# Moving the edge bias and the record moves of a graph kernel to other phases, with 16 piece slots per chain

### What does this kernel compute?

```python
# L0: two GCN convolutions
agg = segment_sum(h[src] * norm[:, None], dst, num_segments=n)
# L1: GAT, four heads
e = leaky_relu(a_src[src] + a_dst[dst], 0.2)
m = segment_max(e, dst, num_segments=N)
e = exp(e - m[dst])
# L2: attention, eight heads; edge_length has one number per edge
attn = einsum('ehd,ehd->eh', q[row], k[col]) / sqrt(HD)
edge_bias = silu(edge_length @ We1.T + be1) @ We2.T + be2     # (E, 1) -> (E, 128) -> (E, 8)
attn = (attn + edge_bias) * cut
# L3: messages, segment_sum over dst
```

### Which lines change?

The bias leaves the phase of cells. In `maximum_phase` SyncE fetches the weights of eight columns between two quads, ScalarE computes two silus and keeps two units per step from step 6 on (adding the mask of padding as the bias operand of the activation), TensorE adds be2 by a product with a row of ones, and each unit is stored to `bias_dram` from a ring of four. The strips of the cells are still loaded by ScalarE. The adds over all of `big` and the spill in `prepare_phase` are gone. `Moves` runs on GpSimd in gcn1 (chunks 0 to 3) and gcn2 (chunks 4 to 8), without pacing. Each chain of pieces has 16 slots instead of 8. The folds use six banks instead of eight.

```diff
-    k.cells = k.acc[:, 4096:4096 + SUB * P].rearrange("p (r c) -> p r c", c=P)
+    k.cells = k.acc[:, 16 * P:16 * P + 2 * SUB * P].rearrange("p (c r x) -> p c r x", c=2, x=P)
...
 class Moves
-    def gpsimd(self, pool, pace):
-        k = self.k
+        at = (self.lo + c) * CHUNK
+        pool.dma_start(self.k.moved[c % 4], self.blocks[:, at:at + CHUNK, :]).then_inc(self.fetched[c % 4], 16)
+    def gpsimd(self, pool):
+        k, chunks = self.k, self.up - self.lo
...
-                pace(pool, t)
...
 cells_phase: store
-            eng.dma_start(k.cells_dram[bass.DynSlice(place, P, NB), :], k.cells[:, c * SIDE + m, :])\
-                .then_inc(stored[c][m // 4], 16)
+            eng.dma_start(k.cells_dram[bass.DynSlice(place, P, NB), :], k.cells[:, c, s * SIDE + m, :])\
+                .then_inc(stored[c][s][m // 4], 16)
...
 cells_phase: tensor
-                        if units:
-                            mix_step(j, s * U + b, first)
...
 cells_phase: vector, collect
-                            dve.wait_ge(stored[c][m // 4], j * 128 + s * 64)
+                            dve.wait_ge(stored[c][s][m // 4], j * 64)
...
-            dve.wait_ge(added, T // W)
-            lg = k.big[:, :].rearrange("p (t h) -> p t h", h=H2)
-            link(dve, dve.tensor_tensor(lg, lg, neg.unsqueeze(2).to_broadcast([P, T, H2]), ALU.add))
-            dve.tensor_tensor(lg, lg, k.be2[:, :].unsqueeze(1).to_broadcast([P, T, H2]), ALU.add)
...
 prepare_phase
-            sp.dma_start(k.bias_dram, k.big[:, :]).then_inc(spilled, 16)
...
 maximum_phase
+    UNITS, FEW, LEAD = T // 4, T // 8, 6
...
         @block.sync
+            def fetch(f):
+                if f >= 2:
+                    sp.wait_ge(hidden, 2 * (f - 1))
+                sp.dma_start(wide_w[:, f % 2, :], k.w_rows_dram[f * SIDE:(f + 1) * SIDE, :]
+                             .rearrange("t q -> (t q)").partition_broadcast(P)).then_inc(fetched[f % 2], 16)
+            fetch(0)
+            fetch(1)
             for z in range(AHEAD):
                 store_quad(k, sp, kept, z)
+                if z + 2 < FEW:
+                    fetch(z + 2)
...
         @block.scalar
+            def silu(n):
+                if n >= 2:
+                    act.wait_ge(mixed, n - 1)
+                act.activation(hid[:, n % 2, :], wide_w[:, n // 2 % 2, n % 2 * 4 * P:(n % 2 + 1) * 4 * P], ACT.Silu,
+                               bias=k.be1[:, 0:1], scale=k.we1[:, 0:1]).then_inc(hidden, 1)
+            def keep(n):
+                act.wait_ge(mixed, n + 1)
+                if n >= 4:
+                    act.wait_ge(stored[n % 4], n // 4 * 16)
+                for t in range(4):
+                    ins = act.activation(bias[:, n % 4, t * H2:(t + 1) * H2], mix[n % 2][:, t * H2:(t + 1) * H2],
+                                         ACT.Identity, bias=k.loc[:, 4 * n + t:4 * n + t + 1])
+                ins.then_inc(added, 1)
+                act.wait_ge(added, n + 1)
+                act.dma_start(k.bias_dram[:, n * 4 * H2:(n + 1) * 4 * H2], bias[:, n % 4, :]).then_inc(stored[n % 4], 16)
...
                     act.wait_ge(taken, (m - STRIPS + 1) * H1)
                 load(m)
+                f = m - LEAD
+                if 0 <= f < FEW:
+                    act.wait_ge(fetched[f % 2], 16 * (f // 2 + 1))
+                    silu(2 * f)
+                    silu(2 * f + 1)
+                if 1 <= f <= FEW:
+                    keep(2 * f - 2)
+                    keep(2 * f - 1)
...
         @block.tensor
+            def mix_unit(n):
+                pe.wait_ge(hidden, n + 1)
+                if n >= 2:
+                    pe.wait_ge(added, n - 1)
+                pe.matmul(mix[n % 2][:, 0:4 * H2], k.ones[0:1, :], level, start=True, stop=False, skip_group_check=True)
+                for t in range(4):
+                    ins = pe.matmul(mix[n % 2][:, t * H2:(t + 1) * H2], hid[:, n % 2, t * P:(t + 1) * P],
+                                    k.we2t[:, :], start=False, stop=True, skip_group_check=True)
+                ins.then_inc(mixed, 1)
...
 gather_phase
+        if chunks:
+            moves = Moves(k, *chunks)
+            @block.gpsimd
+            def _(pool):
+                moves.gpsimd(pool)
...
 build
-        run(gather_phase, "gcn1", k.h, k.strips, k.total)
+        run(gather_phase, "gcn1", k.h, k.strips, k.total, (0, CHUNKS // 2))
...
-        run(gather_phase, "gcn2", k.h, k.strips, k.total)
+        run(gather_phase, "gcn2", k.h, k.strips, k.total, (CHUNKS // 2, CHUNKS))
```

More of the change, by code:

```diff
@@ L255, in allocate @@
     k.pos = hh[0:EP, EC:2 * EC].bitcast(I32)
-    k.moved = [xx[:, m * CHUNK * UNIT * 4:(m + 1) * CHUNK * UNIT * 4].rearrange("p (j f) -> p j f", f=UNIT * 4)
+    k.moved = [room[:, m * CHUNK * UNIT * 4:(m + 1) * CHUNK * UNIT * 4].rearrange("p (j f) -> p j f", f=UNIT * 4)
                for m in range(4)]
-    k.move_to = [hh[:, m * CHUNK:(m + 1) * CHUNK].bitcast(I32) for m in range(4)]
+    k.move_to = [k.acc[:, NP + m * CHUNK:NP + (m + 1) * CHUNK].bitcast(I32) for m in range(4)]
     HOT = P * 2 * 8 // 2
@@ L267, in allocate @@
     k.cell_rows = k.big[:, 2 * T:2 * T + QJ * 2 * P].rearrange("p (j c) -> p j c", c=2 * P)
-    k.cells = k.acc[:, 4096:4096 + SUB * P].rearrange("p (r c) -> p r c", c=P)
-    k.addr_row = [k.acc[32:33, 2048:2048 + Q // 2].bitcast(I32), k.acc[64:65, 2048:2048 + Q // 2].bitcast(I32)]
-    k.addr_seam = k.acc[96:97, 2048:2049].bitcast(I32)
-    k.cell_seam = k.acc[:, 4096 + SUB * P:4096 + (SUB + 1) * P]
+    k.cells = k.acc[:, 16 * P:16 * P + 2 * SUB * P].rearrange("p (c r x) -> p c r x", c=2, x=P)
+    k.addr_row = [xx[32:33, 0:Q // 2].bitcast(I32), xx[64:65, 0:Q // 2].bitcast(I32)]
+    k.addr_seam = xx[96:97, 0:1].bitcast(I32)
+    k.cell_seam = k.acc[:, 16 * P + 2 * SUB * P:16 * P + (2 * SUB + 1) * P]
     k.strips = [k.big[:, m * HALF_NP:(m + 1) * HALF_NP] for m in range(4)]
@@ L897, with __init__ @@
     SETS = 3
-    def __init__(self, nc, k):
-        self.nc, self.k = nc, k
+    def __init__(self, k, lo, up):
+        self.k, self.lo, self.up = k, lo, up
         self.fetched = [k.sem(f"move_fetched{m}") for m in range(4)]
@@ L914, in fetch @@
                 self.landed(pool, r, (last - r + self.SETS - 1) // self.SETS)
-        pool.dma_start(self.k.moved[c % 4], self.blocks[:, c * CHUNK:(c + 1) * CHUNK, :]).then_inc(self.fetched[c % 4], 16)
-    def gpsimd(self, pool, pace):
-        k = self.k
+        at = (self.lo + c) * CHUNK
+        pool.dma_start(self.k.moved[c % 4], self.blocks[:, at:at + CHUNK, :]).then_inc(self.fetched[c % 4], 16)
+    def gpsimd(self, pool):
+        k, chunks = self.k, self.up - self.lo
         for c in range(2):
             self.fetch(pool, c)
-        for c in range(CHUNKS):
-            if c + 2 < CHUNKS:
+        for c in range(chunks):
+            if c + 2 < chunks:
                 self.fetch(pool, c + 2)
@@ L937, in gpsimd @@
         for r in range(self.SETS):
-            self.landed(pool, r, (MOVES // HALF - r + self.SETS - 1) // self.SETS)
+            self.landed(pool, r, (chunks * CHUNK // HALF - r + self.SETS - 1) // self.SETS)
 def rank_phase(nc, k):
@@ L975, in cells_phase @@
 def cells_phase(nc, k):
-    moves = Moves(nc, k)
     turned, copied, drained, listed, halved, sined, taken, staged = (k.sem("cut_" + s) for s in (
@@ L983, in cells_phase @@
     rowed = [k.sem(f"cut_rowed{r}") for r in range(4)]
[L984 to L987, removed]
+    gathered, mapped, kept, addressed, made, grown, joined = (k.sem("cell_" + n) for n in (
+        "gathered", "mapped", "kept", "addressed", "made", "grown", "joined"))
     celled = [k.sem("cell_up"), k.sem("cell_down")]
-    stored = [[k.sem(f"cell_stored{c}{b}") for b in range(2)] for c in range(2)]
+    stored = [[[k.sem(f"cell_stored{c}{s}{b}") for b in range(2)] for s in range(2)] for c in range(2)]
     seam_stored = k.sem("cell_seam_stored")
@@ L997, in cells_phase @@
     tiles = [(m, m * P, min(P, T - m * P)) for m in range(TILES)]
[L998 to L1003, removed]
     cell_bank = ((k.psum[0], k.psum[1]), (k.psum[6], k.psum[7]))
@@ L1006, in cells_phase @@
     rounds = [(j, min(4, QJ - 1 - j)) for j in range(0, QJ - 1, 4)] + [(QJ - 1, 1)]
-    both = T // (2 * SIDE)
     def store(eng, c, j, s):
@@ L1030, in _ @@
             cell_rows(pool)
[L1032 to L1035, removed]
         @block.sync
@@ L1064, in _ @@
                     .then_inc(addressed, 16)
[L1066 to L1070, removed]
-            sp.wait_ge(addressed, 48)
[L1072 to L1077, removed]
+            sp.wait_ge(addressed, 48)
+            with sp.Fori(0, CELL_TURNS) as j:
                 for s in range(2):
@@ L1080, in _ @@
             for c in range(2):
-                for b in range(2):
-                    sp.wait_ge(stored[c][b], 4 * 16 * 2 * CELL_TURNS)
+                for s in range(2):
+                    for b in range(2):
+                        sp.wait_ge(stored[c][s][b], 4 * 16 * CELL_TURNS)
```

(88 more changed lines are left out.)

### What does the profiler show before the change?

How to read it: one execution, slowest core, us unless ns; L and a number is a source line. 1 busy time by engine, 2 the same in 40 slices (tenths; PEclk the granted TensorE clock), 3 DMA queues, 4 the chain that set the end, 5 groups by cost and what they waited for, 6 DMA issues and landing times. The chain is left out here.

```text
span 11858.6 us, 183096 instructions
## 1 busy us (share of the span) xinstructions
PE 7046.0 (59%) x38485; PEld 5486.1 (46%) x38486; DVE 8063.0 (68%) x21893; ACT 2369.6 (20%) x6240; POOL 5619.7 (47%) x5516
## 2 busy tenths in 40 slices
PE   4899970066666637979400000677567777776398
PEld 4777760056666624545200000666455555555344
DVE  8999990168888892020599998888667777777601
ACT  0111110022222200010100000222145555555100
POOL 0677777622222200000077777777257777776000
PEclk9555555555555558989655555877679999999699
DMA  1000000056666656858366666888633333334176
GB/s 39 2 2 2 2 2 2 26 171 200 203 201 200 202 153 232 306 190 305 117 203 203 203 203 181 254 256 251 129 94 104 101 102 102 101 103 95 17 290 253
DMA packets 1113316, 1719.53 MB, mean 145 GB/s; under 512 B 250772, under 2 KB 814832, under 8 KB 1074864
## 3 DMA queue, kind: packets, MB, share of 16 engines
q1 hardware_dynamic: 565328, 1055.25, 26.5%
q0 software_dynamic: 204496, 358.11, 12.2%
q10 hardware_dynamic: 343056, 302.11, 8.6%
HBM read 1290.72 MB, written 424.01 MB: 145 GB/s over the span
## 5 line engine op out<-in xcount | busy, mean ns | idle before, releaser
L1458 POOL DMA_INDIRECT big<-tab_h,idx x1728 | 1959.9, 1134 | 2350.5 <-DMA tab_h<-asrc 1755.1
L2262 POOL DMA_INDIRECT big<-tab_kv,idx x1728 | 1674.6, 969 | 885.2 <-issue 468.8
L885 POOL DMA_INDIRECT by_src<-big,h x1568 | 1511.4, 964 | 495.6 <-issue 476.9
L1543 DVE SCALAR_TENSOR_TENSOR acc<-big,room,acc 128x1280 f32<-128x1280 f32 (+1 forms) x960 | 1378.8, 1514 | 21.2 <-DMA big<-cells 21.2
L1269 DVE SCALAR_TENSOR_TENSOR acc<-acc,h,banks 128x128 f32<-128x128 f32 x4094 | 1120.6, 343 | 262.2 <-DMA cells<-acc 260.7
L1807 DVE COPY acc<-banks 128x448 f32<-128x448 f32 x18 | 11.2, 625 | 1569.6 <-PE banks L1776 1568.0
L1776 PE MATMUL banks<-big,h 128*128 128x448 f32 x2744 | 1036.8, 541 | 17.4 <-DMA big<-cells 17.4
L934 POOL DMA_INDIRECT by_dst<-x,h x432 | 417.3, 966 | 1322.1 <-DVE room L398 724.3
L2337 PE MATMUL banks<-big,room 128*128 128x136 f32 x3456 | 635.4, 311 | 446.1 <-DVE acc L2434 444.1
L1666 PE MATMUL banks<-big 128*128 128x132 f32 x3456 | 683.0, 361 | 365.3 <-DVE acc L1691 362.4
L1527 PE MATMUL banks<-ident,acc 128*128 128x128 f32 x196 | 33.7, 348 | 1417.4 <-DVE acc L1543 1416.4
(11 more groups left out here) (476 smaller groups left out, 13244.4 us busy)
## 6 DMA issues: line engine op xcount, KB each, us to landing
big<-cells SPq DMA_DIRECT2D x262, 1568.0 KB, 6.3
cells<-acc SPq DMA_DIRECT2D x2049, 64.0 KB
cells<-acc ACTq DMA_DIRECT2D x2048, 64.0 KB
big<-cells ACTq DMA_DIRECT2D x196, 640.0 KB, 4.1
head_rows<-big SPq DMA_DIRECT2D x432, 264.0 KB, 2.1
big<-head_rows SPq DMA_DIRECT2D x216, 528.0 KB
acc<-w_rows SPq DMA_DIRECT2D x216, 512.0 KB
big<-loc_rows SPq DMA_DIRECT2D x216, 256.0 KB
```

What stands on the lines that cost most here:

```text
L885: pool.indirect_dma_start(k.by_src_dram, bass.IndirectOffsetOnAxis(k.pos[:, t:t + 1], axis=0), k.src_rec[:, t, :], None).then_inc(self.sca ...
L1458: pool.indirect_dma_start(k.stage[:, m % BODY, :], None, k.tab_h_dram, bass.IndirectOffsetOnAxis(k.idx[:, m:m + 1], axis=0)).then_inc(k.ga ...
L1543: ins = dve.scalar_tensor_tensor(mine, strip, k.small_asrc[:, src, h:h + 1], mine, ALU.min, ALU.max)
L2262: pool.indirect_dma_start(far[:, m % (G * RING), 0:2 * C], None, k.tab_kv_dram, bass.IndirectOffsetOnAxis(k.idx[:, m:m + 1], axis=0)).then ...
```

### What were the times without the change?

| | |
|---|---|
| time, median of 3 | 11,864.83 us (11,859.02 to 11,871.73) |
| profiled execution, its own time | 11,860.36 us |
| its span | 11,858.6 us |
| busy, of the span | PE 59%, PEld 46%, DVE 68%, ACT 20%, POOL 47% |

### Did it help?

The kernel now needs 2.8% less time.

The changed kernel takes 11,532.93 us (median of 4, 11,532.44 to 11,537.76), the kernel before 11,868.17 us beside it: ratio 0.972, interval 0.9703 to 0.9736, 335 us less. Forecast were 11,665 us.

The account below looks back on a forecast made before the run. VectorE was taken to bound the phase of cells, and the bias chain the maximum phase. Removals of 315 us, less 10 us for moves and 105 us for the bias, gave -200 us: 11,665 us, between 11,560 and 11,790 us.

Parts of the forecast that it names:

- the loop of the phase of cells: VectorE decides there; without bias and moves 216 of 256 half turns gain 1.23 us each, 266 us.
- The adds and the spill: Two closing adds over the logits go, 29 us; the 7 MB spill leaves the preparation, 20 us.
- The moves: On GpSimd in two products with TensorE busy throughout and DMA at 0.84; 10 us charged for both.
- The bias in the maximum phase: Two units, a silu, keeps and handovers make 6.2 us a step; 75 us over 216 steps, 105 us with denser DMA.
- denser transfers: In the maximum phase, DMA at 0.63 plus weights and stores, perhaps 30 us more.
- the sum itself: Over the kernel: -315 + 10 + 105 = -200 us, giving 11,665 us.

### Why was the prediction wrong?

The kernel became 335 us faster, 11,868 to 11,533 us; forecast were 200 us, 11,665 us, in a range from 11,560 us that the time fell below. The direction was right.

**The main cause is the loop of the phase of cells.** From its first sum to its last it fell from 1,981.9 to 1,700.5 us, 281 us. Forecast were 266 us, read from the tail of the same loop, where bias and moves were over and a half turn took 6.77 us in place of 8.00. The tail was a true preview (the new loop needs 6.66 us a half turn). What slowed the loop were the refills of weights for the bias, 512 KB each: with them left out of the kernel before, and all of its silus, products, keeps and moves kept, the loop took 1,709 us and the waits for stores between 2,600 and 4,000 us fell from 215 to 4 us. The 16 slots, which look like the cure for those waits, did nothing: with 8 slots in the changed kernel the loop took 1,699.8 us.

**The adds and the spill.** Forecast were 49 us; from the last sum to the first matmul of the product the time fell by 39.4 us. The two adds gave their 29 us, VectorE's wait for the end of the preparation fell from 26.9 to 10.7 us, and a wait of 6.4 us for the end of the phase of cells came into view, of which the adds had covered all but 1.1 us.

**The moves.** 10 us were charged for them beside the two products; from the first matmul of these to the last the time went from 1,144.6 to 1,145.1 us. The DMA share rose from 0.84 to 0.88, and TensorE stayed busy all of the time.

**The bias in the maximum phase.** Forecast was a chain of 6.2 us per step (two units in turn on TensorE, a silu, a keep) in place of 5.85 us, 75 us over 216 steps, and 30 us for denser transfers, 105 us in all. The strips took 104.7 us longer, 1,518.7 against 1,414.0 us, at 6.39 us a step. That the total fits is luck in part, as the split was off: the chain is longer than forecast, with a level product, silu and keeps of 0.61, 0.81 and 0.72 us where 0.48, 0.76 and 0.55 us were put down, and the transfers were not what held it. With the level product (the row of ones times be2) left out of the changed kernel, the strips took 1,442.9 us though the DMA share rose from 0.86 to 0.92.

**The step that failed is the sum itself**: it ended at the phases that the diff touches and held all others for unchanged. By stage these phases, with the lists between the products and the maximum, come to -281.4 - 39.4 + 0.5 + 3.9 + 104.7 = -212 us, near the forecast of -200. The attention phase, with the same instructions, fell from 2,357.2 to 2,224.0 us, another 133 us, and without it the time would have lain inside the range. The cause is where the code of VectorE's loop lies in its program. The change puts 41 more instructions ahead of it (3,624 in the built program in place of 3,583). In the kernel before, the loop fetched instructions again in every turn, 284 times in the phase, VectorE stood still for about 3.5 and 1.7 us in a turn of some 43 us, and TensorE waited and fell to half its clock for a while; after the change there are 22 fetches. With 41 idle memsets put ahead of the loop in the kernel before, and nothing else, the fetches fell to 23, the phase to 2,247 us and the time by 128 us (ratio 0.9894, 0.9878 to 0.9911, on a second chip). With 215 memsets put ahead of it in the changed kernel, which makes a shift of 256 in all, 283 fetches came back, the phase took 2,344 us and the kernel 11,666 us.

The Trainium skill, "Runtime: NRT & Kernel Launch", section on instruction fetch mechanics, says that most engines hold 32 KiB of instructions as two blocks of 256, and that a taken branch whose target lies outside of them has to wait for a fetch. That a shift of 256 brings the fetches back agrees with it, and so does the place of the first and longer gap, right behind the branch that ends a turn. With 96 memsets ahead of the loop in place of 41 the trace doesn't agree: VectorE runs 323 instructions from one such branch to the next in every trace, so by that rule a loop that is free of fetches at a shift of 41 would be free at 96 too, but 284 fetches stayed. The measurement decides. In the traces a fetch brings 8,192 bytes, and the fetches of a turn come when VectorE is at about instruction 7, 15, 146 and 270 of the 323 before the change (medians), the same with the shift of 256, and at 6, 48, 178 and 309 with the 96 memsets. The last two move with the shift and are some 130 instructions apart. A reading that fits all of these is that the code counts in pieces of about 128 instructions, and that a turn which touches four of them fetches again, one which touches three does not; no other shift was run to test it. The fetches alone aren't the cost either: with the 96 memsets they and the gap of about 3 us stayed, the second gap of the turn went, and the phase took 2,260.6 us. Most of the 133 us goes where the two gaps come together.

**What stays open.** The start of the span up to the loop of cells is 22 us longer after the change. The scatter of GpSimd there takes 1,988 to 1,990 us in every trace of the kernel before and its variants and 2,008 to 2,010 us in every one of the changed kernel and its variants, with the same instructions; its cause wasn't looked for. How much the refills cost the loop of cells by holding ScalarE, whose stores then went out 2.9 us late in the turn looked at, and how much by sharing the transfer engines, where a store took 4.0 us in place of 1.6 us to land, wasn't separated either. And 128 us came back with the 41 memsets where the phase fell by 133 us with the change; these were taken on different chips.

### What carries over to other kernels?

Where a loop has a stretch in which the work to be moved is already over, that stretch prices the removal (266 us forecast from it, 281 us measured), and it also tells which part of a change is idle: here the tail ran at full pace with 8 slots, and 16 gave nothing. Work added to another phase must be priced as a chain of handovers (here 2 units, a silu and a keep, 6.39 us), not by the busy share of its engines. And a change that only shifts code can move a phase that it doesn't touch: where a loop in the trace shows idle time by "issue" once in a turn and steady packets on the instruction queue, its time may depend on its place, and a comparison of versions should be made with that in mind; 41 idle instructions were worth 128 us here.

### What did the runs show of the hardware?

The stall of a loop that fetches its instructions again was about 5 us of VectorE in a turn of some 43 us, in one gap of up to 3.7 us and one of up to 2.0 us. It costs more engines than one: the granted clock of TensorE over 1,000 us of the attention phase was 0.91 to 0.92 with the stalls and 0.97 to 0.99 without them, and after a gap of 5.1 us four matmuls took 1.25 us where they had taken 0.63 us. The first gap alone, with 96 idle memsets ahead of the loop, gave a clock of 0.92 as well but a phase of 2,261 us in place of 2,357 us, as GpSimd went on with its gathers (781 in 1,000 us, against 747 with both gaps and 796 with none). A store of 64 KB issued 0.1 us behind a refill of 512 KB took 4.1 us to land, where 1.6 us was usual. Two chips differed by 0.3% on the same kernel (11,867.4 and 11,907.8 us), so runs are compared by their ratio to the kernel before.
